# Second attention: two score banks instead of three, the third given to turned contexts, rows of maxima and some projections, with another order of work

### Which function is being tuned?

```python
    q = _svd_moe(hidden_states, qWm, qU, qS, qV, qb, top_idx, gates) * SCALE
    k = _svd_moe(hidden_states, kWm, kU, kS, kV, kb, top_idx, gates)
    v = _svd_moe(hidden_states, vWm, vU, vS, vV, vb, top_idx, gates)
    q, k, v = (shp(q), shp(k), shp(v))
    attn = jax.nn.softmax(jnp.einsum('bhsd,bhtd->bhst', q, k), axis=-1)
    ctx = jnp.einsum('bhst,bhtd->bhsd', attn, v)
    ctx = ctx.transpose(0, 2, 1, 3).reshape(B, S, D)
    out = _svd_moe(ctx, oWm, oU, oS, oV, ob, top_idx, gates)
...
h = h + _L0_ffn_ref(_layernorm(h, axis=-1), ...)
```

### What was edited?

The third score bank goes: scores alternate between two banks. Bank T now takes x, m, o0, wv and pl, and several other kinds change between A and B. The tables of all five engines for the second attention are replaced. The first attention and every computation stay as they are.

```diff
-EXTRA = {False: None, True: 'sc'}
+EXTRA = {False: None, True: None}
...
-         True: dict(x="B", m="B", q0="A", k0="B", ct1="A", o0="A", o1="B", wo="A", q1="A", k1="B", ct0="B", v0="A", v1="B", t0="A", t1="A", wq="B", wk="A", wv="A", pl="A")}
+         True: dict(x="T", m="T", q0="B", k0="A", ct1="A", o0="T", o1="B", wo="A", q1="A", k1="A", ct0="A", v0="B", v1="B", t0="A", t1="B", wq="B", wk="A", wv="T", pl="T")}
...
 SECOND = dict(
-    PE="""1:pv/-1/3.3 3:m/0/1,q0_/1/0 5:q0/1/0 7:x/-1/3 9:pv/0/0.0 11:pv/0/0.1 12:k0_/1/0 14:k0/1/0 15:ct1/-1/0 17:pv/0/0.2
-    18:pv/0/0.3 20:o0_/-1/0,m/0/2 22:o0/-1/0 23:o1_/-1/0 24:pv/0/1.0 26:o1/-1/0,wv_/1/0 28:pv/0/1.1 29:wv/1/0,k1_/1/0
-    31:k1/1/0 32:q1_/1/0,q1/1/0 34:pv/0/1.2 36:x/0/0 37:pv/0/1.3 39:m/0/3 40:pv/0/2.0 42:wq_/2/0,wq/2/0,v0_/1/0 44:x/0/1
-    45:v0/1/0 47:pv/0/2.1,pv/0/2.2 49:pv/0/2.3 51:wo_/0/0 52:wo/0/0,v1_/1/0 53:v1/1/0,t0/2/0 54:pv/0/3.0 56:m/1/0,t1/2/0
-    57:x/0/2 59:pv/0/3.1 61:wk_/2/0,wk/2/0,ct0/0/0 63:pv/0/3.2""",
...
-    ACT="""2:pv/-1/3.3 9:q0/1/0,pv/0/0.0 10:pv/0/0.1 12:pv/0/0.2 14:k0/1/0 16:ct1/-1/0 20:pv/0/0.3 23:pv/0/1.0 29:pv/0/1.1
-    30:k1/1/0 31:pv/0/1.2 37:pv/0/1.3 38:q1/1/0,pv/0/2.0 41:pv/0/2.1 47:pv/0/2.2 50:pv/0/2.3 52:pv/0/3.0 54:t0/2/0
-    56:pv/0/3.1,t1/2/0 57:pv/0/3.2 63:ct0/0/0""",
...
+    PE="""1:pv/-1/3.3 3:q0_/1/0 5:q0/1/0 7:k0_/1/0,m/0/1 9:x/-1/3 10:k0/1/0 12:pv/0/0.0 13:pv/0/0.1 15:pv/0/0.2 17:ct1/-1/0
+    18:m/0/2,pv/0/0.3 20:o0_/-1/0 21:o0/-1/0 23:k1_/1/0,o1_/-1/0 25:k1/1/0 26:o1/-1/0 28:pv/0/1.0 29:wv_/1/0 30:wo_/0/0
+    32:wo/0/0,wv/1/0 34:pv/0/1.1 35:pv/0/1.2 37:x/0/0,q1_/1/0 39:pv/0/1.3 40:m/0/3,q1/1/0 42:x/0/1,v0_/1/0 44:pv/0/2.0
+    46:v0/1/0,ct0/0/0 48:pv/0/2.1 49:pv/0/2.2 51:v1_/1/0,v1/1/0 53:pv/0/2.3,m/1/0 55:t0/2/0,wq_/2/0 57:wq/2/0,x/0/2
+    58:t1/2/0,wk_/2/0 59:pv/0/3.0 61:pv/0/3.1 63:wk/2/0,pv/0/3.2""",
...
+    ACT="""5:pv/-1/3.3 9:pv/0/0.0 10:q0/1/0,pv/0/0.1 11:k0/1/0 12:pv/0/0.2 18:ct1/-1/0 21:pv/0/0.3 26:k1/1/0 27:pv/0/1.0
+    29:pv/0/1.1 35:pv/0/1.2 39:pv/0/1.3 40:q1/1/0 43:pv/0/2.0 49:pv/0/2.1 51:pv/0/2.2,ct0/0/0 53:pv/0/2.3,pv/0/3.0
+    55:t0/2/0 56:pv/0/3.1,pv/0/3.2 61:t1/2/0""",
...
```

More of the change, by code:

```diff
@@ L83 @@
-    57:x/0/2 59:pv/0/3.1 61:wk_/2/0,wk/2/0,ct0/0/0 63:pv/0/3.2""",
-    DVE="""3:m/0/1 9:x/-1/3 12:q0/1/0 18:k0/1/0 20:m/0/2 22:o0/-1/0 26:o1/-1/0 29:wv/1/0 32:k1/1/0 36:x/0/0 39:m/0/3 40:q1/1/0
-    42:wq/2/0 45:x/0/1 46:v0/1/0 52:wo/0/0 53:v1/1/0 55:m/1/0 59:x/0/2 61:wk/2/0""",
-    ACT="""2:pv/-1/3.3 9:q0/1/0,pv/0/0.0 10:pv/0/0.1 12:pv/0/0.2 14:k0/1/0 16:ct1/-1/0 20:pv/0/0.3 23:pv/0/1.0 29:pv/0/1.1
-    30:k1/1/0 31:pv/0/1.2 37:pv/0/1.3 38:q1/1/0,pv/0/2.0 41:pv/0/2.1 47:pv/0/2.2 50:pv/0/2.3 52:pv/0/3.0 54:t0/2/0
@@ new lines @@
+    18:m/0/2,pv/0/0.3 20:o0_/-1/0 21:o0/-1/0 23:k1_/1/0,o1_/-1/0 25:k1/1/0 26:o1/-1/0 28:pv/0/1.0 29:wv_/1/0 30:wo_/0/0
+    32:wo/0/0,wv/1/0 34:pv/0/1.1 35:pv/0/1.2 37:x/0/0,q1_/1/0 39:pv/0/1.3 40:m/0/3,q1/1/0 42:x/0/1,v0_/1/0 44:pv/0/2.0
+    46:v0/1/0,ct0/0/0 48:pv/0/2.1 49:pv/0/2.2 51:v1_/1/0,v1/1/0 53:pv/0/2.3,m/1/0 55:t0/2/0,wq_/2/0 57:wq/2/0,x/0/2
+    58:t1/2/0,wk_/2/0 59:pv/0/3.0 61:pv/0/3.1 63:wk/2/0,pv/0/3.2""",
+    DVE="""7:m/0/1 10:x/-1/3 13:k0/1/0 16:q0/1/0 18:m/0/2 21:o0/-1/0 28:k1/1/0 32:wv/1/0 35:wo/0/0 37:x/0/0 38:o1/-1/0 40:m/0/3
@@ new lines @@
+    42:x/0/1 44:q1/1/0 48:v0/1/0 51:v1/1/0 53:m/1/0 56:wq/2/0 57:x/0/2 63:wk/2/0""",
+    ACT="""5:pv/-1/3.3 9:pv/0/0.0 10:q0/1/0,pv/0/0.1 11:k0/1/0 12:pv/0/0.2 18:ct1/-1/0 21:pv/0/0.3 26:k1/1/0 27:pv/0/1.0
+    29:pv/0/1.1 35:pv/0/1.2 39:pv/0/1.3 40:q1/1/0 43:pv/0/2.0 49:pv/0/2.1 51:pv/0/2.2,ct0/0/0 53:pv/0/2.3,pv/0/3.0
+    55:t0/2/0 56:pv/0/3.1,pv/0/3.2 61:t1/2/0""",
+    POOL="""3:cs/-1/3 16:uo/0/0 19:mh/0/2 20:uv/1/0 22:wsv/1/0 28:mh/0/3 30:vc/0/3 32:cs/0/0 35:cs/0/1 37:uk/2/0 39:uq/2/0
+    42:mh/1/0 43:rb/0/0 45:wsq/2/0 49:vc/1/0,mh/1/1 50:wsk/2/0 53:vc/1/1 59:cs/0/2 60:vc/1/2 62:wso/0/0""",
@@ L93 @@
+    SP="""10:sr/0/3 13:md/0/1 19:sw/1/0 22:sr/1/0 27:md/0/2 29:sr/1/1,md/0/3 42:prep/2/0 43:rs/0/0 53:st/-1/0 55:sw/1/1 56:sr/1/2
+    61:md/1/0""",
 )
```

### What does the profiler show before the change?

The page is one execution under the profiler, slowest core; times in us unless marked ns, Lnnn a source line. Parts: engine busy times, 40 slices in busy tenths (PEclk is TensorE's granted clock), DMA queues, the critical chain, the costliest instruction groups (busy, mean ns, idle before and its releaser), DMA issues.

```text
span 1673.8 us, 42935 instructions
## 1 busy us (share of the span) xinstructions
PE 1459.2 (87%) x12951; PEld 689.4 (41%) x12951; DVE 1327.9 (79%) x2480; ACT 1110.4 (66%) x1749; POOL 788.6 (47%) x1598
## 2 busy tenths in 40 slices
PE   3487777887878877379999999999999999999997
PEld 2255555555555555222333333334333343333332
DVE  6477887777777875368998988989898989988982
ACT  2355555555555555117887888788788878887876
POOL 5366666666665655423353344344333434343322
PEclk9688888998998997569999999999999999999999
DMA  6445555455555542122222222222232223222211
GB/s 178 126 152 163 171 164 158 157 168 169 175 163 166 162 146 84 38 88 83 81 67 85 91 80 79 89 85 71 90 95 85 60 91 97 68 84 83 74 49 38
DMA packets 173751, 182.36 MB, mean 109 GB/s; under 512 B 21185, under 2 KB 165481, under 8 KB 173681
## 3 DMA queue, kind: packets, MB, share of 16 engines
q1 hardware_dynamic: 170608, 173.07, 33.3%
q0 software_dynamic: 3072, 8.39, 1.7%
HBM read 96.20 MB, written 83.89 MB: 108 GB/s over the span
## 4 chain that ended last, share of the span: by engine, by line
PE 52%; DVE 3%; ACT 1%; issue 1%; SPq 0%; DMA 0%; POOL 0%; DVEq 0%; POOLq 0%
PE ctxp L773 14%; PE sc L708 9%; PE mx L718 5%; PE bankT L708 3%; PE bankA L860 3%; PE bankB L849 3%; PE bankB L832 3%; PE bankA L849 3%; PE bankA L832 3%; DVE mf L956 2%; PE bankB L792 2%; PE bankB L785 1%; PE bankB L860 1%; PE bankA L817 1%; PE bankA L802 1%
## 5 line engine op out<-in xcount | busy, mean ns | idle before, releaser
L956 DVE TENSOR_REDUCE mf<-mx 128x1 f32<-128x512 f32 x1024 | 661.5, 684 | 78.8 <-PE mx L718 69.7
L890 ACT ACTIVATE prob<-sc,unfit_f 128x512 f32<-128x512 f32 x688 | 453.7, 694 | 115.0 <-PE sc L708 112.2
L718 PE MATMUL mx<-kstack,qstack 56*128 56x512 f16 x1024 | 349.9, 391 | 8.4 <-DVE mf L956 4.0
L773 PE MATMUL ctxp<-prob,vp 128*32 128x512 f32 x2048 | 269.2, 604 | 0.0
L890 ACT ACTIVATE prob<-bankT,unfit_f 128x512 f32<-128x512 f32 x336 | 232.7, 693 | 37.4 <-PE bankT L708 36.0
L890 ACT ACTIVATE prob<-sc,unfit_a 128x512 f32<-128x512 f32 x256 | 172.5, 689 | 116.0 <-PE sc L710 116.0
L708 PE MATMUL sc<-qstack,kstack 58*128 58x512 f16 x688 | 245.3, 384 | 1.1 <-ACT prob L890 1.0
L958 DVE TENSOR_REDUCE mf<-mx 128x4 f32<-128x512 f32 x256 | 170.9, 682 | 46.1 <-PE mx L720 45.5
L1103 POOL TENSOR_SCALAR msmall<-mf 128x16 f32<-128x16 f32 x128 | 32.7, 256 | 363.4 <-DVE mf L956 347.8
L710 PE MATMUL sc<-qstack,kstack 58*128 58x128 f16 x1024 | 103.3, 228 | 83.5 <-DVE mf L958 65.2
L1069 POOL COPY vp<-vs 128x64 f32<-128x64 f32 x512 | 95.1, 238 | 96.8 <-DVE vs L991 95.4
(11 more groups left out here) (279 smaller groups left out, 2621.2 us busy)
## 6 DMA issues: line engine op xcount, KB each, us to landing
kstack<-k_stack SPq DMA_DIRECT2D x256, 96.0 KB, 2.2
qstack<-q_stack SPq DMA_DIRECT2D x256, 96.0 KB, 2.3
q_stack<-part_q SPq DMA_DIRECT2D x64, 256.0 KB, 2.2
k_stack<-part_k SPq DMA_DIRECT2D x64, 256.0 KB, 2.4
res<-h_rows SPq DMA_DIRECT2D x32, 512.0 KB, 3.8
pe_t<-in_c_pe SPq DMA_DIRECT2D x16, 512.0 KB, 3.9
h_rows<-emb_t SPq DMA_DIRECT2D x16, 512.0 KB, 2.7
q_stack<-part_q SPq DMA_DIRECT2D x64, 128.0 KB, 2.1
```

The lines of the kernel that those rows point to most:

```text
L718: return mm(to[:], qstack[rows, g, jj, t * P:(t + 1) * P], kstack[rows, g, jj, :], start=True, stop=True)
L773: last = mm(ctxp[32 * j:32 * j + 32, :], vp[:, step, h, :], prob[:, at + j, :], start=(step == 0), stop=(step == ph.steps - 1))
L890: nc.scalar.activation(prob[:, at, :], scores[ph.score_bank[g * NB + k]][:], ACT.Exp, scale=unfit[fam][:, 0:1]).then_inc(s["exp_done"], 1)
L956: ins = nc.vector.tensor_reduce(to[:, t, j:j + 1], maxima[ph.max_bank[g * NB + k]][:], AX.X, ALU.max, negate=True)
```

### How long did it take before?

| what | value |
| --- | --- |
| median of 3 runs | 1677.81 us (1676.81 to 1678.23) |
| profiled execution | 1675.63 us, span 1673.8 us |
| busy over the span | PE 87%, DVE 79%, ACT 66%, POOL 47% |
| 1000 to 1200 us (second attention) | PE busy 199.62 us, DVE 180.14, ACT 163.70, POOL 78.70, granted clock 1.00 |
| 1200 to 1400 us | PE busy 199.71 us, DVE 179.97, ACT 167.46, POOL 84.50, granted clock 1.00 |

### What was expected?

TensorE was taken as the bound in the second attention. Later exponentials were to cost 16 us and the shared bank to give back 7, so about 9 us slower: 1686 us, range 1663 to 1711.

### What happened to the run time?

Run time went up by 0.6%.

| | median | range |
| --- | --- | --- |
| before | 1678.02 us | 1673.88 to 1681.54, 8 runs |
| after | 1688.24 us | 1683.97 to 1692.71, 8 runs |

The ratio after to before is 1.006, with a 95% interval of 1.0044 to 1.0076: the change costs 10.2 us. The two profiled executions have spans of 1673.8 and 1687.0 us.

What follows compares the result with a forecast made beforehand.

Steps and rivals of the forecast that it cites:

- That it would be slower, about 9 us: Second attention: the change makes the kernel about 9 us slower, 16 minus 7; chance of slower 0.55.
- The price of the bank: Second attention: scores wait for the exponential two blocks back, not three; 1 us per item, 16 us in all.
- 12 jobs at 0.25 us: Twelve other ScalarE jobs per item push exponentials back, about 0.25 us each for those the new table does not hide.
- The gain of the shared bank: Turned contexts leave bank B, saving waits of 4.3 and 2.3 us: 0.65 us per item, at most about 10 us.
- hides two thirds: Assumed share of the ScalarE jobs' delays that the new table hides, leaving 1 us per item.
- The other side: Fitted table hides later exponentials wholly and removes some pair stalls: 0.7 us less per item, 1666 us; chance of faster 0.33.

### Why was the prediction right, and where its terms were off?

**The main cause.** The change takes the third score bank away, and the fitted table with its shared bank (T, which turned contexts, rows of maxima, half of o and wv now use) gives back most of that, not all. With the old table and map and two score banks instead of three, and nothing else changed, the kernel took 1715.33 us, 40 us more than the kernel before in the same set of runs (1674.83 us, ratio 1.0237). The new table and map bring it to 1688.24 us (ratio 1.006), still 10.2 us over before. What remains, in the traces: 3.9 us in items 0 to 13 (a steady item takes 57.70 instead of 57.27 us), 5.8 us in the last two items, 3.6 us in the lead-in (the work for item 0 ahead of the first maxima block), and small differences elsewhere; the two profiled executions differ by 13.2 us.

**That it would be slower, about 9 us.** Forecast 1686 us, measured 1688.24 us. The direction came from the right mechanism, that the third score bank is worth more than what the shared bank and the new order give: a score must now wait for the exponential two blocks back instead of three, and ScalarE's other jobs push the exponentials back. With the new table, two results taken out of their banks earlier and bank T empty, giving the third score bank back took the kernel from 1765.01 to 1755.77 us, with 3.8 us less in the steady items and 6.2 us less in the last two. Those are the two places, and nearly the sizes, in which the changed kernel lost. The transfer from that kernel to the changed one is close, but it is an argument and not shown: the two kernels also wait for bank B, and the changed kernel itself cannot be run with a third score bank, since bank T would have to be both the shared bank and the score bank. In the steady items of the changed kernel the 0.43 us are not idle time of TensorE (0.9 us idle of 580 in both kernels), so which matmuls lose them stays open. That the total came within 2.2 us of the forecast is luck: the steady items lost less than the forecast said, and places that it did not consider lost the rest.

**The price of the bank: sized for the steady items only, and too high there.** The prediction took 12 jobs at 0.25 us, 3 us per item, as the price of the bank, two thirds of it hidden: 1 us per item and 16 us in all, less 7 us that the shared bank would give. With the old table the bank cost 2.46 us per item. Net the prediction has 0.56 us per item; measured were 0.43 us. The rest of the loss came where the prediction did not look.

**The gain of the shared bank: the step that failed.** The prediction counted the waits of turned contexts in bank B, 0.65 us per item, at most 10 us. Two measurements contradict this sum. With the old table and two score banks, moving turned contexts and rows of maxima to the idle bank gave nothing (1716.93 us with them moved, 1715.33 without), and TensorE's matmuls for them had shown no idle time ahead of them in bank B. With the new table, shared bank and two take-outs earlier, moving them back into bank B cost 50 us (1747.81 against 1697.92 us, ratio 1.0406 against 1.0106). The bank's worth is not in the waits it removes from the old order but in the order it allows: a product that keeps bank B from block 3 until VectorE takes it out at block 16, with rows of maxima at block 7 in between, goes only if those have another bank. The profile of before could not show a wait in an order that it did not have. The part of the 40 us that new table and map win back together stood in the prediction as "hides two thirds", an assumption; by items 0 to 13 it is 30.2 of 34.1 us (835.2 to 805.0 us, over 801.1 us before).

**The last two items: not in the prediction.** There is no work for later items left, so ScalarE's 42 to 43 us are near the bound and TensorE waits between scores. The last item takes 53.8 us from first to last score instead of 45.5 (item 14 gives 2.3 us back, 54.8 instead of 57.1), and its mean granted clock is 0.87 instead of 1.00: in part of it matmuls run at 1.2 GHz, a score taking 0.60 us instead of 0.39. The two kernels with the old table and two score banks have the same order there, and their last items took 49.5 us at a clock of 1.00 and 53.7 us at 0.91. So two score banks alone do not make the clock fall, and about 4 us can be the clock and about 4 us the waits themselves. The changed kernel's own last item says much the same: over 54 and 46 us the same 294 matmuls keep TensorE busy for 49.24 instead of 44.35 us, 4.9 us more, and its idle time grew by 3.1 us. It was not tried to hold the clock up there with other work.

**The lead-in: not in the prediction.** Ahead of item 0 nothing hides a wait for a bank. The new map puts k0, q1 and k1 in bank A and both halves of v in B, and the stretch from the gates to the first maxima block grows from 22.1 to 25.7 us. With the old map and two score banks it is 22.2 us (705.0 to 727.2), so it is not the number of score banks; the order of the work there is the same in all these kernels, which leaves the map. The clock can add to it: in the changed kernel with the two take-outs earlier, same map, the stretch took 28.2 us (702.4 to 730.6), with the same waits for the banks, but each half of v took 2.7 us instead of 1.5. So the 3.6 us of one profile can differ from execution to execution.

**The other side did not come.** The prediction gave a fitted table that hides the later exponentials wholly a chance of a third. It hides 30.2 of 34.1 us in the steady items, which comes close, and the two ends decide.

### What carries over to other kernels?

A buffer that a profile shows as hardly waited for is priced only for the order of work at hand: take it away, or move a user into it, and the order decides the price (for the same two kinds of work in bank B or T: 0 us with one order and map, 50 us with the other). Look at the beginning and the end of a pipelined loop by themselves: with the steady item nearly unchanged, 9.4 of the 13.2 us between the two traces were there. Where one engine runs out of filler work, as this kernel's TensorE does in the last item, a shallower ring can cost twice, by its waits (3.1 us more idle time in the last item here) and by the clock that TensorE loses behind them (4.9 us).

### What did the runs show of the hardware that was not expected?

In the last item of the changed kernel the clock fell behind short gaps only: over the six score blocks from 1617.1 us on TensorE was never idle for over 0.49 us at a stretch, and from 1621.1 us matmuls ran at the lower level (0.60 us instead of 0.39). With the old table and two score banks there are gaps of up to 0.7 us in the steady items (21 waits of a score for ScalarE, 9.1 us in all, between 1000 and 1580 us), and the granted clock stayed at 1.00. So the longest single gap does not tell by itself whether the clock falls.
